# Layer-norm moments of six batches on ScalarE, and both packings of expert weights in the first layer's phase

### What does this kernel compute?

```python
def _layernorm(x, axis=-1, eps=1e-05):
    m = jnp.mean(x, axis=axis, keepdims=True)
    v = jnp.var(x, axis=axis, keepdims=True)
    return (x - m) / jnp.sqrt(v + eps)
...
x = x + _L0_gnn_ref(_layernorm(x, axis=-1), adj, L0_gnn_W, L0_gnn_a)
x = x + _L0_ffn_ref(_layernorm(x, axis=-1), ...)   # 8 experts, top 2, H = 256
x = x + _L1_gnn_ref(_layernorm(x, axis=-1), adj, L1_gnn_W, L1_gnn_a)   # 8 heads
x = x + _L1_ffn_ref(_layernorm(x, axis=-1), ...)   # 8 experts, top 2, H = 512
```

### What does the change do?

Batches 0 and 1 keep VectorE's batch-norm instructions. For batches 2 to 7, ScalarE sums each tile's row in a first pass (Copy with an accumulated output), VectorE turns the sums into the mean and its negative, ScalarE sums the squares of the differences in a second pass, and VectorE makes the variance of that. Both packings are issued in attention 0, in steps 2 and 4, and waited for at that phase's end.

```diff
+            def pack(L):
+                W1, W2 = matrices[L]
+                H, pk_d = W1.shape[2], K["pk_dram"][L]
+                sp.dma_start(pk_d[:, :, 0:H].rearrange("e p h -> p e h"), W1.rearrange("e p h -> p e h")).then_inc(s_pk, 16)
+                for k in range(H // P):
+                    sp.dma_start(pk_d[:, :, H + k * D:H + (k + 1) * D].rearrange("e p d -> p e d"),
+                                 W2[:, k * P:(k + 1) * P, :].rearrange("e p d -> p e d")).then_inc(s_pk, 16)
...
-                if b == 2:
-                    R.sp_pack(sp)
+                if b in (2, 4):
+                    pack(b // 2 - 1)
...
             R.sp_pads(sp)
+            sp.wait_ge(s_pk, 16 * sum(m[0].shape[2] // P + 1 for m in matrices))
...
+    BY_ACT = range(2, B)
...
+    scraps = [p[:, :, :].rearrange("p g (t d) -> p (g t) d", d=D) for p in bp]
...
-                if b == 1:
-                    R.sp_pack(sp)
...
                 dve.wait_ge(s_add, 2 * c + 2)
+                if c in BY_ACT:
+                    return
                 for t in range(NT):
                     ins = dve.bn_stats(stats[:, t, :], x_sb[:, c * NT + t, :])
...
+            def mean(c):
+                k = c - BY_ACT[0]
+                dve.wait_ge(s_s1, k + 1)
+                dve.tensor_scalar(mv[:, c * NT:(c + 1) * NT, 0], sums[:, 0, :], 1.0 / D, None, ALU.mult).then_inc(s_m, 1)
+                dve.tensor_scalar(sums[:, 0, :], sums[:, 0, :], -1.0 / D, None, ALU.mult).then_inc(s_mean, 1)
+
+            def variance(c):
+                k = c - BY_ACT[0]
+                dve.wait_ge(s_s2, k + 1)
+                dve.tensor_scalar(mv[:, c * NT:(c + 1) * NT, 1], sums[:, 1, :], 1.0 / D, EPS, ALU.mult, ALU.add).then_inc(s_var, 1)
...
                     if b == -1 and h < B - 2:
                         add_outputs(h + 2)
+                    if b == -1 and 1 <= h < B - 1:
+                        if h > 1:
+                            variance(h)
+                        mean(h + 1)
+                    if b == -1 and h == B - 1:
+                        variance(h)
                     if prepare:
                         prepare_at(b + 1, 1 - s, 2 * h)
...
+            def moments(c):
+                k = c - BY_ACT[0]
+                xt = lambda t: x_sb[:, c * NT + t, :]
+                act.wait_ge(s_add, 2 * c + 2)
+                wait(act, s_var, c)
+                for t in range(NT):
+                    ins = act.activation(scraps[0][:, t, :], xt(t), ACT.Copy, accum_out=sums[:, 0, t:t + 1])
+                ins.then_inc(s_s1, 1)
+                act.wait_ge(s_mean, k + 1)
+                for t in range(NT):
+                    ins = act.activation(scraps[1][:, t, :], xt(t), ACT.Square, bias=sums[:, 0, t:t + 1], accum_out=sums[:, 1, t:t + 1])
+                ins.then_inc(s_s2, 1)
...
                 for h in range(NH):
+                    if b == -1 and h in BY_ACT:
+                        moments(h)
                     if work:
                         compare(b, s, h)
```

More of the change, by code:

```diff
@@ L104, in router @@
     pfx = px[1][:, 0:(NT + 1) * E].rearrange("p (t e) -> p t e", e=E)
-    s_w, s_ex, s_exd, s_pk, s_c, s_k, s_kd = S("w"), S("ex"), S("exd"), S("pk"), S("c"), S("k"), S("kd")
+    s_w, s_ex, s_exd, s_c, s_k, s_kd = S("w"), S("ex"), S("exd"), S("c"), S("k"), S("kd")
     s_wrg, s_bw, s_brp, s_br = S("wrg"), S("bw"), S("brp"), S("br")
@@ L135, in sp_params @@
         sp.dma_start(pk_d[:, :, H + HB * D:H + HB * D + EX].rearrange("e p w -> p e w"), ex[:, :, :]).then_inc(s_exd, 16)
[L137 to L141, removed]
     def sp_pads(sp):
@@ L152, in sp_pads @@
         sp.wait_ge(s_exd, 16)
-        sp.wait_ge(s_pk, (HB + 1) * 16)
         sp.wait_ge(s_pad, (E + 1) * 16)
@@ L392, in act_prefix @@
         act.activation(pfs[:, :, :], pfx[:, :, :], ACT.Copy).then_inc(s_pf, 1)
-    R.sp_setup, R.sp_params, R.sp_pack, R.sp_pads = sp_setup, sp_params, sp_pack, sp_pads
+    R.sp_setup, R.sp_params, R.sp_pads = sp_setup, sp_params, sp_pads
     R.pool_setup, R.pool_roots, R.pool_gate, R.pool_scatter = pool_setup, pool_roots, pool_gate, pool_scatter
@@ L582, in _, with phase_gat0 @@
                     split_w(i + AHEAD)
-def phase_gat0(nc, sb, pb, sem, K, x_dram, adj, W, a, layer):
+def phase_gat0(nc, sb, pb, sem, K, x_dram, adj, W, a, layer, matrices):
     x_sb, mask_dram = K["x"], K["mask_dram"]
@@ L652, in phase_gat0 @@
     s_out, s_den, s_rd, s_att, s_full = sem("g0_out"), sem("g0_den"), sem("g0_rd"), sem("g0_att"), sem("g0_full")
+    s_pk = sem("g0_pk")
     s_neg, s_e, s_up = sem("g0_neg"), sem("g0_e"), sem("g0_up")
@@ L1145, in phase_gat1 @@
     xT = T("xT", [P, 2, N], FP32)
+    BY_ACT = range(2, B)
     stats = T("stats", [P, NT, 6], FP32)
+    sums = T("sums", [P, 2, NT], FP32)
     mv = T("mv", [P, B * NT, 2], FP32)
@@ L1190, in phase_gat1 @@
     s_c, s_w, s_ws, s_mask = S("c"), S("w"), S("ws"), S("mask")
-    s_add, s_st, s_m, s_var, s_rstd, s_xl, s_xp, s_xT, s_hp, s_hV = (S(n) for n in "add st m var rstd xl xp xT hp hV".split())
+    s_add, s_s1, s_mean, s_s2, s_st, s_m, s_var, s_rstd, s_xl, s_xp, s_xT, s_hp, s_hV = (S(n) for n in "add s1 mean s2 st m var rstd xl xp xT hp hV".split())
     s_yl = [S(f"yl{i}") for i in range(2)]
@@ L1774, in build @@
         layers = [[A[f"L{L}_ffn_" + n] for n in ("Wr", "br", "W1", "b1", "W2", "b2") + (("gamma", "beta"), ("ln_g", "ln_b"))[L]] for L in range(2)]
-        phase(phase_gat0, A["x"], A["adj"], A["L0_gnn_W"], A["L0_gnn_a"], layers[0])
+        phase(phase_gat0, A["x"], A["adj"], A["L0_gnn_W"], A["L0_gnn_a"], layers[0], [(m[2], m[4]) for m in layers])
         phase(phase_blocks, 0, *layers[0])
```

### Where does the old version spend its time?

The page is one execution under the profiler, slowest core; times in us unless marked ns, Lnnn a source line. Parts: engine busy times, 40 slices in busy tenths (PEclk is TensorE's granted clock), DMA queues, the critical chain, the costliest instruction groups (busy, mean ns, idle before and its releaser), DMA issues. The chain is left out here.

```text
span 1646.9 us, 33709 instructions
## 1 busy us (share of the span) xinstructions
PE 1078.3 (65%) x11463; PEld 1017.7 (62%) x11463; DVE 1148.6 (70%) x2706; ACT 1118.0 (68%) x1840; POOL 854.4 (52%) x666
## 2 busy tenths in 40 slices
PE   4677787761388770356667776877766139999960
PEld 3676777751387760155567676776665129999960
DVE  4698888774275552977779999999997415555534
ACT  5576666731388760199599999989993139999950
POOL 1013555567377774300312476777768727767650
PEclk9889888875599995578888898888987559999985
DMA  7655444111598754622822222323221258888738
GB/s 228 247 169 173 146 145 152 57 53 66 146 262 249 226 172 108 204 77 80 166 91 65 79 91 97 118 80 105 80 73 44 68 180 253 252 255 255 254 118 262
DMA packets 149562, 244.94 MB, mean 149 GB/s; under 512 B 28679, under 2 KB 102676, under 8 KB 148368
## 3 DMA queue, kind: packets, MB, share of 16 engines
q1 hardware_dynamic: 132112, 207.08, 41.3%
q0 software_dynamic: 17280, 35.70, 6.1%
HBM read 190.46 MB, written 60.37 MB: 152 GB/s over the span
## 5 line engine op out<-in xcount | busy, mean ns | idle before, releaser
L1640 ACT ACTIVATE g_near<-g_s_row,g_steep 128x1024 fp8e4<-128x1024 f32 x400 | 420.6, 1137 | 29.1 <-DMA g_s_row<-rows_dram 17.3
L475 POOL DMA_INDIRECT y_dram<-f_ys,f_Xb x284 | 310.6, 1094 | 163.8 <-DVE f_ys L496 101.5
L187 POOL DMA_INDIRECT xs_dram<-r_row,r_pos x256 | 319.7, 1249 | 128.5 <-issue 80.4
L1584 PE MATMUL g_bp<-g_G,g_near 128*128 128x102 bf16 x4096 | 237.9, 228 | 156.6 <-DVE g_near L1450 156.4
L1584 PEld LDWEIGHTS g_bp<-g_G,g_near 128*128 128x128 fp8e4 x4096 | 229.9, 110 | 169.5 <-issue 169.3
L542 PE MATMUL f_ops<-f_wp,f_g 128*128 128x128 f32 x1704 | 262.6, 277 | 21.6 <-DVE f_yt L493 21.1
L542 PEld LDWEIGHTS f_ops<-f_wp,f_g 128*128 128x128 f32 x1704 | 226.8, 192 | 26.9 <-issue 26.1
L578 ACT ACTIVATE f_g<-f_hps,f_wp 128x256 f32<-128x256 f32 x426 | 203.2, 478 | 39.9 <-PE f_hps L534 35.2
L487 DVE TENSOR_TENSOR f_w1l<-f_wp,f_w1h 128x256 fp32r<-128x256 f32 (+1 forms) x142 | 79.1, 557 | 141.6 <-ACT f_w1h L569 141.6
L922 PE MATMUL attout<-V,Pt 128*128 128x129 f32 x1024 | 153.5, 313 | 27.1 <-DVE Pt L761 27.1
L922 PEld LDWEIGHTS attout<-V,Pt 128*128 128x128 f32 x1024 | 144.7, 225 | 28.3 <-DVE Pt L761 28.3
(11 more groups left out here) (249 smaller groups left out, 2188.1 us busy)
## 6 DMA issues: line engine op xcount, KB each, us to landing
f_wp<-pk_dram SPq DMA_DIRECT2D x71, 579.0 KB, 4.4
raw<-in_adj SPq DMA_DIRECT2D x64, 512.0 KB, 7.2
g_s_row<-rows_dram SPq DMA_DIRECT2D x64, 512.0 KB, 3.7
f_wp<-pk_dram SPq DMA_DIRECT2D x71, 322.0 KB, 3.6
f_Xb<-xs_dram SPq DMA_DIRECT2D x142, 144.0 KB, 3.4
mask_dram<-mask SPq DMA_DIRECT2D x16, 512.0 KB, 3.8
g_near<-y_dram SPq DMA_DIRECT2D x8, 1024.0 KB, 8.1
g_mask<-mask_dram SPq DMA_DIRECT2D x8, 1024.0 KB, 6.4
```

The lines of the kernel that those rows point to most:

```text
L187: pool.indirect_dma_start(rows_d, bass.IndirectOffsetOnAxis(ap=pos[:, c % 2, k, t:t + 1], axis=0), row[:, c % RB, k, t, :], None, bounds_c ...
L475: pool.indirect_dma_start(y_d.rearrange("n k d -> (n k) d"), bass.IndirectOffsetOnAxis(ap=Xb[:, i % XB, r, D:D + 1].bitcast(U32), axis=0), ...
L1584: ins = pe.matmul(bp[h % 2][:, t // 4, (t % 4) * 6 * C:(t % 4 + 1) * 6 * C], near[:, k % 3, j, t * P:(t + 1) * P], G[:, s, j, h, :, :], st ...
L1640: ins = act.activation(near[:, k % 3, j, :], s_row[:, k % 3, :], ACT.Relu, scale=STEEP, bias=steep[:, s, j, h:h + 1], saturate=False)
```

### How fast was the old version?

| what | value |
|---|---|
| median of 3 runs | 1648.24 us (1644.83 to 1648.91) |
| profiled execution / its span | 1648.6 us / 1646.9 us |
| busy share of the span: PE, DVE, ACT, POOL | 65%, 70%, 68%, 52% |
| load of one batch of outputs (g_near<-y_dram), issue to landing | 8.1 us (median of 8) |
| 820 to 860 us: busy DVE, ACT | 29.95, 39.98 of 40 us |
| 900 to 940 us: busy DVE, ACT | 38.90, 39.95 of 40 us |

### Faster or slower?

Slower: a run takes 0.65% more time than it did.

The changed kernel takes 1658.86 us (median of 8 runs, 1656.72 to 1661.13) against 1648.15 us before: a ratio of 1.0065, 95% interval 1.0054 to 1.0076. It is slower by 10.7 us, inside the forecast range and 4 us above the forecast. Its profiled span is 1657.0 us.

The account below looks back on a forecast made before the run. The prediction took the second attention layer's start to be a chain run on VectorE, ScalarE and the sync queue, with ScalarE nearly always busy afterwards. Sum: 1648.2 - 15 + 2 + 20 = 1655 us, range 1641 to 1669.

Parts of the forecast that it names:

- The moments: Second attention layer's start: a two-pass chain across engines replaces VectorE's statistics for six batches; first comparison later, plus 20 us.
- The forecast's way to the other side: Accumulating pass costs only 0.2 us an operation, chain adds 8 us, all 17 us return: 1640 us; faster given 0.26.
- The loads behind e1T: Second attention layer's start: ScalarE copies e1T about 11 us later; its store, first row load and last three output loads follow.
- the walk through both engines' order: From 665 us, VectorE's and ScalarE's operations followed in order: first comparison at 725 to 733 us instead of 707.85.
- The packing: Later in the second attention layer: ScalarE's 17.26 us wait for a row load behind the packing mostly returns, minus 15 us.
- VectorE's lateness: Second attention layer, at ScalarE's 17.26 us wait: VectorE is itself late, so only 15 us counted as coming back.
- The packing in the first layer: First attention layer: packing follows a load of adjacency tiles and can delay a mask store, plus 2 us.
- the disturbance that did not come: First attention layer: the packing moved there can delay a mask store, plus 2 us.

### Why was the prediction right, and which of its steps missed?

**The main cause.** The kernel became 10.7 us slower because ScalarE's moments delay the first comparison of the second attention layer. With the moments alone moved, the kernel took 1668.7 us, 1.21% more than before. The packing's move gives back about half of that: with it alone the kernel took 1637.79 us, 0.57% less. The sum of the two, 10.5 us, is the whole effect within what the two runs can tell, about 3 us each.

**The moments: plus 20 us forecast, 20.9 us found.** The 20.9 us are the first comparison's delay in the trace (728.74 against 707.85 us; 23.2 us counted from each phase's first load); the moments alone cost 19.9 us of time. The forecast said that the two passes with their hand-overs replace 2.5 us of VectorE's work by 6 or 7 us per batch. That held where nothing else stood between: the variance of batch 4 came at 698.76 us and the next at 705.32. The two after it were 10.9 and 10.5 us apart, with batch 0's preparation between the passes. The groups of ScalarE in the changed kernel, 640 to 760 us (busy us, mean ns):

```profile
L1676 ACT ACTIVATE g_bp<-x_sb,g_sums 128x128 f32<-128x128 f32 x48 | 16.9, 353 | 2.1 <-DVE g_sums L1381 2.1
L1672 ACT ACTIVATE g_bp<-x_sb 128x128 f32<-128x128 f32 x48 | 12.6, 262 | 19.6 <-DVE g_mv L1386 19.6
L1672 ACT ACTIVATION_READ_ACCUMULATOR g_bp<-x_sb 128x1 f32 x48 | 9.0, 187 | 0.0
L1676 ACT ACTIVATION_READ_ACCUMULATOR g_bp<-x_sb,g_sums 128x1 f32 x48 | 8.9, 186 | 0.0
```

The first pass of batch 2 ran from 662.99 to 665.43 us, 2.44 us for eight tiles, and the second from 665.96 to 669.15, 3.19 us; 2.4 to 3.2 us had been forecast. The Trainium skill, page "ScalarE: Activation LUTs", section "What ACT_TABLE_LOAD costs", says that a pointer operand adds about 93 ns to an activation. The trace fits it: 353 ns with the pointer bias against 262 without, though the function differs too (Square and Copy). The forecast's way to the other side wanted 0.2 us an operation, a chain of 8 us and the whole stall back; an operation repeated every 0.29 and 0.39 us, the start came 23 us later, and 11.5 us of the stall came back.

**The loads behind e1T: right, and the largest single piece of the delay in the traces.** The forecast was that ScalarE's copy of e1T (the scores from whose store each head's row is loaded) comes about 11 us later and drags the last three loads of outputs along the sync queue. The store went out at 680.78 us instead of 672.00 (11.1 us later counted from each phase's first load). Putting only this copy ahead of the moments of batch 3 brought the kernel from 1658.86 to 1651.2 us and the first comparison 10.3 us forward, of 23. The exponentials of batch 0 and the copy of its table G behind the moments of batches 6 and 7 were part of the forecast only as the walk through both engines' order; putting the exponentials and the first of G's two copies ahead too gave 1645.71 us.

**The packing: minus 15 us forecast, 11.5 us found. This term was mis-sized.** The packing's move alone saved 9.4 us of time (6.3 to 12.5), and 11.5 us in the trace. The 17.26 us stall did vanish, but the forecast took off 2 us for VectorE's lateness, and 5.8 us was due. ScalarE, no longer held up, runs into the limit on its three buffers of compared heads: it waited 2.33 and 3.47 us for products of TensorE, whose input waited for VectorE's masking. VectorE was late in both kernels, with two comparisons in 3.23 us and a mask in 4.32 us, where neighbouring ones took 1.41 and 2.29; the long stall had hidden it, for with the packing alone moved the same two waits came (2.34 and 3.42 us). The stall itself was a queue effect: before the change, the row load was issued at 795.91 us behind the packing, whose issue had held the sync queue since 779.50 us, in a stretch where the DMA engines were fully busy (share 1.09 from 780 to 800 us). ScalarE resumed at 811.04, 15.1 us after the issue; the median of such loads is 3.7 us. The Trainium skill, page "DMA: Bandwidth & Descriptors", section "Queues, rings and completion order", says that each DMA engine consumes descriptors in ring order; the 15.1 us of the load behind the packing fit it.

**The packing in the first layer: plus 2 us forecast, none found.** The first attention layer's last padding transfers began at 398.09 us with the change, 400.47 with the packing alone and 399.08 before: within what the traces differ by among themselves. The store of masks there was issued at 229.71 us instead of 223.41 and delayed nothing behind it. Nor was the second attention layer late: its first load was issued between 637.62 and 639.50 us in the four traces with both packings in the first layer, and at 639.96 and 640.83 in the two without.

So the direction was right and so was the largest term. Of the 4 us between forecast and result, the packing's smaller return (3.5 us) and the moments' slightly larger cost (0.9 us), less 2 us for the disturbance that did not come, make 2.4; the rest, about 1.5 us, is below what the runs of the parts can tell. That the forecast came so near owes something to luck: the missing 2 us stood against the packing's 3.5.

**What stays open.** With three preparation steps put ahead, the start is still 8.6 us longer than before. Counted from each phase's first load, batch 0's exponents then begin on VectorE only 1.8 us late (693.85 us), but the second copy of G starts 8.6 us late (713.92 us). The copies before:

```profile
701.41 2.02 ACT L1672 ACTIVATE g_G<-g_g 128x2176 bf16<-128x2176 f32 x1 [6.44 <-DVE g_g L1423]
...
705.92 2.02 ACT L1675 ACTIVATE g_G<-g_g 128x2176 bf16<-128x2176 f32 x1 [2.01 <-DVE g_g L1428]
```

So most of what is left arises among the moments of batches 6 and 7, and a part of it is order once more, on VectorE: the exponentials are there at 699.06 us, but VectorE multiplies by them only at 701.87, behind the mean of batch 6; G's first copy ends at 707.71, but VectorE uses it only at 710.22, behind the mean of batch 7. How the 8.6 us divide between order and the serial chain of first pass, mean, second pass and variance was not tested; a later mean, or a second buffer for the sums, was not tried.

### What carries over to other kernels?

Work moved to an idle engine is inserted into that engine's program order: look for the short operations that now stand behind it, and for what hangs on them. Here a copy of 1.01 us held three loads, and moving it alone won back 6 to 8 us. A statistic in two passes with hand-overs between engines is a chain; compare its latency, not the busy time that it takes off the fuller engine (9.6 us off VectorE, 23 us onto the start, of which a better order gave back 14.6). And a stall that is removed returns only what the next limit leaves: 11.5 of 17.26 us here.

### What did the runs show that was not expected?

Each accumulated activation is followed by an instruction of its own that reads the accumulator, 0.19 us long; it overlaps its neighbours, and a pair repeats every 0.29 us in the first pass. TensorE took 5.60 us for a head's 64 products after an idle of 3.46 us, with a mean granted clock of 0.55 of full from 817 to 824 us, near the lower of its two levels (1.2 GHz); the next head's 64 took 3.06 us, at a granted clock of 1.00 from 825.7 to 829 us.

VectorE's slow operations (pairs of comparisons in 3.23 and 3.79 us, a mask in 4.32) fell while GpSimd ran its own additions and multiplications, about 801 to 813 us; the next mask, at 815.27, took 2.27 us. The kernel before shows the same some 21 us earlier. That the one slows the other is not shown by a run.
